# V of twenty heads made for four heads at a time, with 512-column matmuls

**Profiler page.** How to read it: one execution, slowest core, us unless ns; L and a number is a source line. 1 busy time by engine, 2 the same in 40 slices (tenths; PEclk the granted TensorE clock), 3 DMA queues, 4 the chain that set the end, 5 groups by cost and what they waited for, 6 DMA issues and landing times.

```text
span 531.9 us, 9795 instructions
## 1 busy us (share of the span) xinstructions
PE 520.5 (98%) x3221; PEld 462.3 (87%) x3221; DVE 332.6 (63%) x703; ACT 354.6 (67%) x743; POOL 264.4 (50%) x223
## 2 busy tenths in 40 slices
PE   7999999999999999999999999999999999999897
PEld 6888888878888888999999999999999999997586
DVE  6354444276666677666766666666666677766855
ACT  4666665656666767767767776777767777766730
POOL 2444444364455545564646556465564646542340
PEclk9999999999999999999999999999999999999999
DMA  5445635323333221122121122211132322121002
GB/s 184 139 139 166 209 99 163 95 79 99 99 99 95 63 82 51 51 59 60 59 59 52 47 59 59 59 59 55 46 124 77 138 61 60 42 58 41 1 1 80
DMA packets 23495, 43.43 MB, mean 82 GB/s; under 512 B 3632, under 2 KB 3888, under 8 KB 23216
## 3 DMA queue, kind: packets, MB, share of 16 engines
q1 hardware_dynamic: 23472, 43.13, 27.0%
HBM read 41.03 MB, written 2.10 MB: 81 GB/s over the span
## 4 chain that ended last, share of the span: by engine, by line
PE 90%; DVE 5%; ACT 2%; DMA 1%; POOL 1%; issue 0%; SPq 0%; DVEq 0%; ACTq 0%
PE p_v L627 5%; PE p_v L625 5%; PE p_o L548 5%; PE p_o L549 5%; PE p_o L550 5%; PE p_v L626 5%; PE p_t L548 5%; PE p_t L550 5%; PE p_t L549 5%; PE acc L639 5%; PE acc L640 5%; PE p_t L611 5%; PE acc L641 5%; PE p_o L670 3%; PE p_o L672 3%; PE p_o L671 3%
## 5 line engine op out<-in xcount | busy, mean ns | idle before, releaser
L1193 DVE TENSOR_TENSOR w_lo<-raw,w_hi 128x512 fp32r<-128x512 f32 x64 | 44.2, 690 | 77.0 <-ACT w_hi L782 77.0
L1062 POOL TENSOR_TENSOR wo_lo<-raw,wo_hi 128x512 fp32r<-128x512 f32 x31 | 40.2, 1297 | 100.7 <-ACT wo_hi L936 97.2
L858 ACT ACTIVATE probs<-p_s,nbias,rq_t 128x256 f32<-128x256 f32 x128 | 71.3, 562 | 19.4 <-DVE nbias L1295 19.4
L782 ACT CAST w_hi<-raw 128x512 fp32r<-128x512 f32 x64 | 39.9, 623 | 62.7 <-PE p_t L550 30.3
L625 PE MATMUL p_v<-w_hi,xnt_hi 128*128 128x256 f32 x256 | 77.2, 302 | 0.0
L627 PE MATMUL p_v<-w_hi,xnt_lo 128*128 128x256 f32 x256 | 72.3, 283 | 0.0
L626 PE MATMUL p_v<-w_lo,xnt_hi 128*128 128x256 f32 x256 | 72.2, 282 | 0.0
L1044 POOL TENSOR_TENSOR acc_k<-acc_k,square 128x512 f32<-128x512 f32 x32 | 41.6, 1301 | 52.7 <-ACT square L797 52.7
L1044 POOL TENSOR_TENSOR acc_q<-acc_q,square 128x512 f32<-128x512 f32 x32 | 43.5, 1360 | 40.2 <-ACT square L797 39.9
L912 ACT CAST pt_hi<-p_t 128x512 fp32r<-128x512 f32 x64 | 37.4, 584 | 37.6 <-PE p_t L611 37.6
L1062 POOL TENSOR_TENSOR w_lo<-raw,w_hi 128x512 fp32r<-128x512 f32 x32 | 44.8, 1400 | 23.4 <-ACT w_hi L842 23.4
(11 more groups left out here) (287 smaller groups left out, 1486.7 us busy)
## 6 DMA issues: line engine op xcount, KB each, us to landing
raw<-in_wv SPq DMA_DIRECT2D x36, 256.0 KB, 2.6
raw<-in_wk SPq DMA_DIRECT2D x32, 256.0 KB, 2.6
raw<-in_wq SPq DMA_DIRECT2D x32, 256.0 KB, 2.6
raw<-in_wo SPq DMA_DIRECT2D x31, 256.0 KB, 2.6
ctx_f<-in_ctx SPq DMA_DIRECT2D x4, 512.0 KB, 3.7
xin<-in_x SPq DMA_DIRECT2D x4, 256.0 KB, 3.4
xb<-in_x SPq DMA_DIRECT2D x4, 256.0 KB, 5.6
ctx_kept<-ctx_k SPq DMA_DIRECT2D x1, 1024.0 KB, 5.0
```

Source lines behind the costliest of these rows:

```text
L858: act.activation(probs[:, n, a, :], p_s[:, a, :], ACT.Exp, bias=nbias[:, n, a:a + 1], scale=rq_t[:, 2 * b + a:2 * b + a + 1], accum_out=rs ...
L1062: pool.tensor_tensor(dst, raw[:, slot, :], hi, ALU.subtract).then_inc(w_lo_pool, 1)
L1193: dve.tensor_tensor(w_lo[:, n, 0:NC * DH], raw[:, r, :], w_hi[:, n, 0:NC * DH], ALU.subtract).then_inc(w_lo_dve, 1)
```

**Old kernel.**

| what | value |
|---|---|
| time, median of 3 runs | 533.6 us (533.52 to 533.87) |
| span of the profiled execution | 531.9 us |
| TensorE matmul busy | 520.5 us (98%), 3221 matmuls |
| TensorE weight load busy | 462.3 us (87%) |
| VectorE busy | 332.6 us (63%) |
| ScalarE busy | 354.6 us (67%) |
| GpSimd busy | 264.4 us (50%) |
| granted TensorE clock | 1.00 of full speed |
| chain that ended last | TensorE 90%, VectorE 5%, ScalarE 2% |

**Task.**

```python
q = hidden_states @ Wq + bq            # 512 tokens x 512, times 512 x 4096
k = hidden_states @ Wk + bk
v = hidden_states @ Wv + bv
q, k = rms_norm(q, gq), rms_norm(k, gk)
attn = softmax(einsum('bhqd,bhkd->bhqk', q, k) * scale)
out = einsum('bhqk,bhkd->bhqd', attn, v)
return out.transpose(0, 2, 1, 3).reshape(B, S, 4096) @ Wo + bo
```

**Change tried.** V of pairs 5 to 14 (heads 10 to 29) is made for two pairs at once, in five quads of four heads: one tile is 128 tokens by 512 columns, 12 matmuls of 512 columns. Weights and V of a quad lie where K and Q of heads 0 to 3 and 5 to 8 lay, in turn with the buffers of pairs. Quad 0 is made in the four slots of pair 4, a whole tile in each slot; each later quad is made in the eight slots of the two pairs before it, half a tile (6 matmuls) in each; V of pair 15, still in 256-column matmuls, is spread over the eight slots of pairs 13 and 14. A plan made when the program is written says which weight chunk is loaded and split in which slot: in pairs 3 and 4 there is one V chunk in every slot, from pair 5 on one in each second slot. The loops over pairs are written out on all engines.

```diff
+QUAD = 2 * PW
+FIRST_QUAD = 5
+NQ = 5
+
+def weight_plan():
+    plan = []
+    for p in range(NP - 1):
+        for j in range(4):
+            if p < FIRST_QUAD - 2:
+                v = ("pair", p + 2, j // 2) if j % 2 == 0 else None
+            elif p < FIRST_QUAD:
+                v = ("quad", p - FIRST_QUAD + 2, j)
+            elif p < FIRST_QUAD + 2 * (NQ - 2):
+                u = 4 * (p - FIRST_QUAD) + j
+                v = ("quad", 2 + u // 8, u % 8 // 2) if j % 2 == 0 else None
+            elif p < FIRST_QUAD + 2 * (NQ - 1):
+                v = ("pair", p + 4, j // 2) if j % 2 == 0 else None
+            else:
+                v = None
+            if j % 2:
+                plan.append((p, j, ("out", 2 * p + j // 2), 1))
+            if v:
+                plan.append((p, j, v, 2 if j % 2 else 0))
...
+def v_work(p, j):
+    if p < FIRST_QUAD - 1:
+        return "pair", p + 1, j, range(NC), v_groups_before(p + 1) + j // 2
+    if p == FIRST_QUAD - 1:
+        return "quad", 0, j, range(NC), v_groups_before(FIRST_QUAD) + j
+    u = 4 * ((p - FIRST_QUAD) % 2) + j
+    chunks = range(u % 2 * 2, u % 2 * 2 + 2)
+    q = quad_of(p) + 1
+    if q < NQ:
+        return "quad", q, u // 2, chunks, v_groups_before(FIRST_QUAD + 2 * q) + u // 2
+    if u == 7:
+        chunks = range(2, NC - 1)
+    return "pair", NP - 1, u // 2, chunks, v_groups_before(NP - 1) + u // 4
...
+        wq_hi = [here("wqa_hi", [P, NC, QUAD], F32R, k_at), here("wqb_hi", [P, NC, QUAD], F32R, wh_at)]
+        raw_x = here("raw_x", [P, 512], F32, k_at + 4 * KS)
+        vq_hi = [here("vqa_hi", [P, NT, QUAD], F32R, k_at + 5 * KS), here("vqb_hi", [P, NT, QUAD], F32R, vh_at)]
...
+            def v_tile_quad(q, t, chunks, e):
+                if 0 in chunks:
+                    pe.wait_ge(v_lo_done, e)
+                hi, lo = wq_hi[q % 2], wq_lo[q % 2]
+                tt = slice(t * P, (t + 1) * P)
+                for c in chunks:
+                    if t == 0:
+                        pe.wait_ge(w_lo_pool, PLACE["quad", q, c] + 1)
+                    pe.matmul(p_flat[0], xnt_hi[:, c, tt], hi[:, c, :], start=(c == 0), stop=False)
+                    pe.matmul(p_flat[0], xnt_hi[:, c, tt], lo[:, c, :], start=False, stop=False)
+                    mm = pe.matmul(p_flat[0], xnt_lo[:, c, tt], hi[:, c, :], start=False, stop=(c == NC - 1))
+                if NC - 1 in chunks:
+                    mm.then_inc(v_ready, 1)
...
             # GpSimd, pair(p)
                 for j in range(4):
                     h = 2 * p + j // 2
                     if j % 2 == 0:
                         split_kq_lo(h + 1)
-                        pair_chunk_lo(par, j // 2, 0, 4 + 4 * p + j)
-                    else:
-                        chunk_lo(wo_lo[:], wo_hi[:], 1, 4 + 4 * p + j)
+                    for n in planned(p, j):
+                        planned_lo(n)
...
-            with pool.Fori(0, (NP - 6) // 2) as i:
-                pair(2 * i + 1, 1)
-                pair(2 * i + 2, 0)
-            for p in range(NP - 5, NP - 1):
-                pair(p, p % 2)
+            for p in range(NP - 1):
+                pair(p)
```

More of the change, by code:

```diff
@@ L47 @@
 U1 = 2 * NH
+QUAD = 2 * PW
[20 more added lines that the diff above has]
+                plan.append((p, j, v, 2 if j % 2 else 0))
+    plan.append((NP - 1, 0, ("out", NH - 2), 1))
+    plan.append((NP - 1, 0, ("pair", NP + 1, 0), 0))
+    plan.append((NP - 1, 2, ("pair", NP + 1, 1), 0))
+    return plan
@@ new lines, with planned, turn, same_slot_before @@
+PLAN = weight_plan()
+PLACE = {what: n for n, (p, j, what, slot) in enumerate(PLAN)}
+def planned(p, j):
+    return [n for n, (p_, j_, what, slot) in enumerate(PLAN) if (p_, j_) == (p, j)]
+def turn(n):
+    return sum(PLAN[i][3] == PLAN[n][3] for i in range(n))
+def same_slot_before(n):
+    return max((i for i in range(n) if PLAN[i][3] == PLAN[n][3]), default=None)
+def quad_of(p):
+    return (p - FIRST_QUAD) // 2 if FIRST_QUAD <= p < FIRST_QUAD + 2 * NQ else None
+def v_groups_before(p):
+    q = quad_of(p)
+    if p >= NP - 1:
+        return 2 * FIRST_QUAD + 4 * NQ
+    return 2 * p if q is None else 2 * FIRST_QUAD + 4 * q
@@ L50, in decoder_layer, with v_group_ready @@
+def v_group_ready(p, j):
+    kind, of, t, chunks, e = v_work(p, j)
+    if NC - 1 not in chunks or kind == "pair" and t % 2 == 0:
+        return None
+    return kind, of, t, e
 def decoder_layer(nc, x, ctx_t, wk, wq, wv, wo, bk, bq, bv, bo, gk, gq, qscal, ra_w, base_b, router_b, bm_w,
@@ L94, in decoder_layer @@
         probs = here("probs", [P, 2, 2, S], F32, raw_at + 2 * 2048)
-        w_hi = here("w_hi", [P, 2, NC * PW], F32R)
-        w_lo = here("w_lo", [P, 2, NC * PW], F32R)
+        w_hi, wh_at = place("w_hi", [P, 2, NC * PW], F32R)
+        w_lo, wl_at = place("w_lo", [P, 2, NC * PW], F32R)
         ident = here("ident", [P, P], F32)
@@ L143, in decoder_layer @@
         bb_b = here("bb_b", [P, D], F32, k_at + 14 * KS)
[L144 to L147, removed]
+        wo_30_hi = here("wo_30_hi", [P, D], F32R, k_at + 22 * KS)
+        wo_30_lo = here("wo_30_lo", [P, D], F32R, k_at + 23 * KS)
+        k_31_hi = here("k_31_hi", [P, T], F32R, k_at + 24 * KS)
+        k_31_lo = here("k_31_lo", [P, T], F32R, k_at + 25 * KS)
         q_31_hi = here("q_31_hi", [P, T], F32R, k_at + 9 * KS)
@@ L180, in decoder_layer @@
         wo_last_lo = here("wo_last_lo", [P, D], F32R, q_at + 23 * KS)
-        wo_last_f = here("wo_last_f", [P, D], F32, k_at + 4 * KS)
+        wo_last_f = here("wo_last_f", [P, D], F32, k_at + 13 * KS)
         o_last_hi = here("o_last_hi", [P, T], F32R, q_at + 24 * KS)
@@ L199, in decoder_layer @@
         w_landed = [sem(f"w_landed{r}") for r in range(4)]
+        wx_landed = sem("wx_landed")
         consts_made = sem("consts_made")
@@ L310, in peeled, with raw_of, landed, split_home @@
             return isinstance(n, int) and first <= n < end
+        def raw_of(n):
+            slot = PLAN[n][3]
+            return raw_x[:] if slot == 2 else raw[:, slot, :]
+        def landed(n):
+            slot = PLAN[n][3]
+            return (wx_landed, 16 * (turn(n) + 1)) if slot == 2 else (w_landed[slot], 16 * (NH // 2 + 3 + turn(n)))
+        def split_home(n):
+            kind, *of = PLAN[n][2]
+            if kind == "out":
+                return (wo_30_hi[:], wo_30_lo[:]) if of[0] == NH - 2 else (wo_hi[:], wo_lo[:])
+            if kind == "quad":
+                return [w[of[0] % 2][:, of[1], :] for w in (wq_hi, wq_lo)]
+            return [w[:, of[0] % 2, of[1] * 512:(of[1] + 1) * 512] for w in (w_hi, w_lo)]
+        def v_home(kind, of, t):
+            if kind == "quad":
+                return [v[of % 2][:, t, :] for v in (vq_hi, vq_lo)]
+            return [v[:, of % 2, t - 1:t + 1, :] for v in (v_hi, v_lo)]
         def head(a, h):
@@ L364, in load_wv, with load_planned @@
             def load_wv(pair, c, n):
[L365 to L370, removed]
+                sp.dma_start(raw[:, n, :], wv[2 * pair + c]).then_inc(w_landed[n], 16)
+            quads = wv.rearrange("(a g) p (c n) -> p a g c n", g=2, c=2)
+            def load_planned(n):
+                kind, *of = PLAN[n][2]
+                dst, (signal, value) = raw_of(n), landed(n)
+                if kind == "quad":
+                    a = FIRST_QUAD + 2 * of[0]
+                    dst = dst.rearrange("p (a n) -> p a n", a=2)
+                    src = quads[:, a:a + 2, of[1] // 2, of[1] % 2, :]
+                else:
+                    src = wo[of[0]] if kind == "out" else wv[2 * of[0] + of[1]]
+                sp.dma_start(dst, src).then_inc(signal, 16)
             for n in range(4):
@@ L377, in pair_loads @@
             def pair_loads(p):
-                for j in range(3 if peeled(p, NP - 1, NP) else 4):
-                    if peeled(p, 0, 1) and j < 2:
-                        sp.wait_ge(w_lo_dve, U1 + 3 + j)
-                    else:
-                        sp.wait_ge(w_lo_pool, 4 * p + j - 1 + peeled(p, NP - 1, NP) * (j // 2))
-                    if j % 2:
-                        load_wo(2 * p + j // 2)
-                    else:
-                        load_wv(p + 2, j // 2, 0)
-            pair_loads(0)
-            with sp.Fori(1, 8) as p:
+                for n in [n for j in range(4) for n in planned(p, j)]:
+                    before = same_slot_before(n)
+                    if before is not None:
+                        sp.wait_ge(w_lo_pool, before + 1)
+                    elif PLAN[n][3] < 2:
+                        sp.wait_ge(w_lo_dve, U1 + 3 + PLAN[n][3])
+                    else:
+                        sp.wait_ge(w_lo_pool, n - 1)
+                    load_planned(n)
+            for p in range(10):
                 pair_loads(p)
-            pair_loads(8)
-            pair_loads(9)
             sp.wait_ge(scores_ready, 2 * 18)
@@ L486, in base_out @@
             if t == 0 and chunks[0] == 0:
-                pe.wait_ge(w_lo_pool, NS - 1)
```

(135 more changed lines are left out.)

2 lines of the change are left out of this document (added).

**Estimate beforehand.** The prediction took TensorE to bound the kernel in the attention stretch. Its terms summed as 533.6 - 2.4 (matmuls) + 1.6 (additional splits) + 2.0 (short even slots) = 534.8 us, 8 in 10 between 532.4 and 536.4 us.

**Effect.** Slower: a run takes 0.84% more time than it did.

The changed kernel takes 538.3 us (537.9 to 538.7) where the kernel before takes 533.7 us: a ratio of 1.0084, with an interval of 1.0071 to 1.0097, so it is 4.5 us slower. The granted TensorE clock is 1.00 in all runs.

A forecast was written before the change was run, and what follows sets the result against it.

The forecast's parts named there:

- The 512-column matmuls: V of ten pairs on TensorE: 480 matmuls of 256 columns become 240 of 512, 57.6 to 55.2 us, 2.4 us less.
- The forecast's way to a faster kernel: The 0.08 us gap ahead of V tiles closes in 40 slots (3.2 us), with half the predicted waits: 529.8 us.
- Writing out the loops: Loops over pairs: heads follow every 9.39 us in the loop and in written-out pairs alike, so no gain.
- The additional splits on GpSimd: Odd slots of pairs 3 and 4: q_lo late, scores wait about 0.8 us; pair 4 hides one; two waits, 1.6 us.
- Even slots of pairs 13 and 14: Slots shrink by 0.72 us, the softmax chain doesn't; pt_lo's margin is 0.25 us; four waits of some 0.5 us, 2.0 us.

**Why the prediction was wrong.**

The forecast was 534.8 us (532.4 to 536.4), from a gain of 2.4 us on TensorE and 3.6 us of new waits. The change measured 538.3 us against 533.7 us. **The main cause of the 4.5 us is that V's matmuls and the splits of its weights were moved in time: TensorE then waits about 7.1 us for the other engines, in pairs 3 to 5 (3.4 us) and in pairs 13 and 14 (3.7 us), against 2.6 us that the change saves in matmuls.** The direction, the places and the gain of the forecast held; both sums of waits were too small. (A pair of heads has four slots, two for each head; in even slots GpSimd makes k_lo and q_lo, the low parts of the next head's K and Q.)

- *The 512-column matmuls save 2.4 us (0.230 us each for two of 0.120 us).* Nearly right: 2.6 us. In the quads, where V is made for four heads at a time, these matmuls start 0.22 to 0.24 us apart and a head is 0.13 us shorter, which is 2.0 us over 16 heads. Without its waits pair 4 is 5.2 us longer, where pairs 13 and 14 lost 5.8 us of matmuls: another 0.6 us. The gap of 0.08 us ahead of each V tile stayed, as the sum assumed: the first two starts of a tile lie 0.31 to 0.32 us apart, 0.08 us more than the others. (The forecast's way to a faster kernel closed this gap in 40 slots; quads are made in 36, four of pair 4 and 32 of pairs 5 to 12.)
- *Writing out the loops gives nothing.* Right: with the loops alone written out the kernel takes 533.5 us, a ratio of 0.9997 (0.9987 to 1.0007).
- *The additional splits on GpSimd, in the odd slots of pairs 3 and 4, cost two waits of 0.8 us, 1.6 us, because q_lo comes after the scores want it, and pair 4 hides its own.* This step failed: it put VectorE's part at nothing, and the waits came to 3.4 us. The heads behind the splits of pair 3 and pair 4 became 1.35 and 1.42 us longer, and pair 4 hid less than all: 0.33 us in each of its two heads. With those four splits cut to 8 columns the time falls by 3.6 us to 534.6 us. The step counted GpSimd's queue alone and left out what a later q_lo runs beside: VectorE's scaling of the probabilities, 0.35 us long, took 1.10 us beside q_lo and 1.36 us beside the split that follows. With only that following split cut short, q_lo was as late as ever, the second scaling took 0.34 us and the kernel 536.0 us, 2.3 us less. By the lengths of the heads in that run, the queue cost 1.4 us, near the forecast, and VectorE held up 2.0 us.
- *Even slots of pairs 13 and 14, 0.72 us shorter, wait 0.5 us each, 2.0 us, because pt_lo, the low part of the transposed probabilities, comes 0.25 us ahead of its reader and no earlier.* Right that the short slots wait, too small in its sum: they waited 0.67, 0.60, 1.98 and 0.46 us, 3.7 us. By the distances between TensorE's starts, 2.1 us of this lie ahead of the product with V, which reads pt_lo, and 1.6 us ahead of the output projection, which reads o_lo, the low part of the head's output, and which the forecast left out. That the 2.1 us are so near the forecast's 2.0 us is in part luck, as 1.0 us of them fell in one slot. It is the slot of 1.98 us, in which VectorE's subtraction for the low part of head 31's K began 0.26 us behind GpSimd's subtraction for the output weights and took 1.57 us instead of 0.68 us. With it and the one for Q made one slot earlier, it took 0.68 us, the head went from 9.93 to 8.61 us and the time to 536.8 us. That the short slots are the cause is shown by filling them: 5.8 us of repeated matmuls raised the time by only 2.1 us, to 540.4 us, with heads of 9.38 us again and no waits.

Both misses share one root, in part: the margins were read from the old trace, with every duration taken as it stood there. A VectorE instruction was given the same length wherever it lands, though its length depends on what GpSimd does at that moment. The old trace itself showed this. Timeline of the kernel before, GpSimd's k_lo, VectorE's small product nbias in two slots, and a scaling of the probabilities:

```profile
243.92 1.29 POOL L1070 TENSOR_TENSOR k_lo<-k_all,k_hi 128x512 fp32r<-128x512 f32 x1 [0.28 <-ACT k_hi L845]
...
244.62 0.62 DVE L1295 TENSOR_TENSOR nbias<-nmax,rq_t 128x2 f32<-128x2 f32 x1
...
246.71 0.35 DVE L1302 TENSOR_SCALAR probs<-probs,rinv 128x256 f32<-128x256 f32 x1
...
248.46 0.16 DVE L1295 TENSOR_TENSOR nbias<-nmax,rq_t 128x2 f32<-128x2 f32 x1
```

The product takes 0.62 us beside k_lo, ending 0.03 us behind it, and 0.16 us in the next slot, where it starts at 248.46 us, just as GpSimd's split ends. So the size of the effect could have been read before the change.

The Trainium skill, in "SBUF — State Buffer", section "Who interferes with whom", says that the two engines share a pair of ports to the on-chip memory (SBUF), which one of them gets for a whole instruction while "the other **fully blocks** (not throttle)"; it names `tensor_scalar` among the operations of VectorE that can take that pair, and says that one with two inputs in SBUF contends with GpSimd's reads. The trace agrees as far as it can tell: the 1.10 us scaling began 0.32 us after q_lo and ended 0.14 us behind it, at 266.54 us against 266.40 us. By that section a reduction should not be held up, and the reduction over the scores took its 0.68 us beside the additional split, too. The runs show the holding up; that the ports are its reason no run here separates from other reasons.

What stays open: of the 0.46 to 0.67 us in the other three even slots the trace shows where TensorE starts late, ahead of the product with V in all three and ahead of the output projection in the two of pair 13, but which link of the chain behind these would have to be shortened was not tried.

**What to carry to other kernels.**

Here one engine was 98% busy and the others had margins of 0.25 to 0.34 us behind it, and moving its work from one stage to another cost at both ends: the stage that got shorter ran into the chain of the other engines (3.7 us), and the stage that got the additional splits had its own chain delayed (3.4 us). Before moving work, compare each stage's new length with the longest chain that has to fit into it, and count matmuls per slot, not over the kernel. When a GpSimd instruction gets longer or later, look which VectorE instructions will then start behind it and run beside it; where the old trace shows such an instruction lengthened, give it the end of the GpSimd instruction as its earliest end.

**What the runs showed of the hardware.**

- VectorE instructions of 0.16 to 0.68 us waited for the end of the GpSimd subtraction beside them, and the trace shows that as a longer instruction and not as idle time: a 128 x 256 scaling from 0.35 to 1.10 and 1.36 us, a 128 x 2 product from 0.16 to 1.10 us, a 128 x 512 subtraction with both inputs in on-chip memory from 0.68 to 1.57 us. With the GpSimd instruction cut short the second scaling took 0.34 us, and the subtraction took 0.68 us when it started 0.46 us ahead of GpSimd's or had none beside it.
- Doubling a float32 matmul's columns from 256 to 512 saved little here: 0.23 us for one against 0.24 us for two, and 0.13 us in a head of 9.39 us.
